# Prefix and schedule changes in a Mamba and mixture-of-experts kernel: z in the loop, near inputs on VectorE, deep inputs from step 12, one entry scan per group

## What was changed

- Start: `one_col` and the memsets of the windows' first columns come earlier on GpSimd; three warm-up matmuls in place of five; only the first of the two matmuls that spread the convolution's weights stays ahead of the transposes, the second goes behind the dt projections.
- z's two matmuls and ScalarE's two silus on them move from the prefix to step 1 of TensorE and step 7 of ScalarE.
- x_dbl goes to its own bank. ScalarE takes the three silus of u in another order, and does the softplus of `OWN` ahead of the window decays. The normalizing of the deep tiles, and the last subtraction of the split B, go from VectorE to GpSimd; the copy of `expert_rows` goes from VectorE to ScalarE's step 17.
- The B of the first group (states 15 to 12) isn't read back through DRAM: TensorE spreads it into PSUM straight from `x_dbl`, and VectorE makes `w_input` of that group from there, at step 0. B of state 15 for `OWN` is spread the same way.
- TensorE spreads B three states ahead, no longer two.
- The windows hold both halves side by side within a group, so that groups 1 to 3 take one scan instead of two.
- The deep dt on VectorE moves from step 13 to 11, the deep `w_dtu` on GpSimd from 14 to 12, the deep inputs from 15..19 to 13..17, the gating from 11 on to 12 on; TensorE's `gatesT` from 14 to 15, and its gate 2 and gate 3 from steps 19 and 20 to 17.

```diff
-AHEAD = 2
+AHEAD = 3
-WARM_UP = 5
+WARM_UP = 3
-PE_AT = {'x_dbl': 2, 'dt0': 4, ..., 'gatesT': 14, 'experts': (21, 21, 21, 21), 'flag': 30}
-ACT_AT = {'window1': 5, 'logits': 4, 'silu': 5, 'x_dbl': 10, 'dt': 13, ...}
-PE_FIRST = {'gate0': 16, 'gate1': 16, 'gate2': 19, 'gate3': 20}
-DVE_AT = {'route': 5, 'dt': 13, 'asked': 29, 'gate': (18, 18, 20, 21)}
-POOL_AT = {'window1': 2, 'window2': 5, 'gating': 11, 'dt': 14, 'window3': (15, 16, 17, 18, 19)}
+PE_AT = {'z0': 1, 'z1': 1, 'x_dbl': 3, 'dt0': 4, ..., 'gatesT': 15, 'experts': (21, 21, 21, 21), 'flag': 30}
+ACT_AT = {'window1': 5, 'logits': 2, 'silu': 7, 'x_dbl': 10, 'dt': 13, ...}
+PE_FIRST = {'gate0': 16, 'gate1': 16, 'gate2': 17, 'gate3': 17}
+DVE_AT = {'route': 5, 'dt': 11, 'asked': 29, 'gate': (18, 18, 20, 21)}
+POOL_AT = {'window1': 2, 'window2': 5, 'gating': 12, 'dt': 12, 'window3': (13, 14, 15, 16, 17), 'last_c': 24}
...
+        def both(buf, g):
+            return buf[:, DC * G_AT[g]:DC * G_AT[g + 1]].rearrange("p (h w) -> p h w", h=DC)
...
# GpSimd
+            pool.wait_ge(S["rstd_done"], 3)
+            for n in DEEP_TILES:
+                pool.tensor_scalar(normed(n), x_tok[:, n, :], mv[:, n, 0:1], rstd[:, n:n + 1],
+                                   ALU.subtract, ALU.mult).then_inc(S["deep_normed"], 1)
...
-            window_inputs(0)
+            pool.tensor_tensor(split_BC[LOW:P, :], rest_BC[LOW:P, :], split_BC[LOW:P, :], ALU.subtract).then_inc(S["BC_split"], 1)
...
# ScalarE
-            act.wait_ge(S["near_filled"], near("conv0"))
-            act.activation(u[:, 0, OWN], bu[0][:, :], ACT.Silu, bias=conv_b[:, 0:1]).then_inc(S["u_done"], 1)
             act.wait_ge(S["pool_tapped"], 2 * KCONV - 1)
...
-            for h in range(DC):
-                act.wait_ge(S["near_filled"], near("z%d" % h))
-                act.activation(zs[:, h, :], (post_bank, pre_bank)[h][:, :], ACT.Silu).then_inc(S["zs_done"], 1)
+            act.wait_ge(S["near_filled"], near("conv0"))
+            act.activation(u[:, 0, OWN], bu[0][:, :], ACT.Silu, bias=conv_b[:, 0:1]).then_inc(S["u_done"], 1)
...
+            softplus_log(soft_near[:, :, :], 1)
+            for h in range(DC):
+                softplus_log(soft[:, h, :], 2 + h)
...
             window_decays(0, 0)
-            act.activation(split_BC[MID:P, :], rest_BC[MID:P, :], ACT.Copy).then_inc(S["BC_mid"], 1)
-            for h in range(DC):
-                softplus_log(soft[:, h, :], 2 + h)
...
             decay(1)
+            act.activation(split_BC[MID:P, :], rest_BC[MID:P, :], ACT.Copy).then_inc(S["BC_mid"], 1)
...
# VectorE
-            dve.tensor_copy(expert_bf[GP:GK, :], expert_rows).then_inc(S["expert_done"], 1)
-            norm(DEEP_TILES, 3)
...
+            def near_input(h):
+                w = WIN[GROUPS[0][0]]
+                dtu_w = w_dtu[:, h, OWN0 - w:OWN0].rearrange("p (a w) -> p a w", a=1)
+                dve.tensor_tensor(group_view(w_input, h, 0)[:, :, 1:], dtu_w.broadcast_to([P, len(GROUPS[0]), w]),
+                                  spread[1][:, 0:len(GROUPS[0]) * w].rearrange("p (s w) -> p s w", w=w), ALU.mult).then_inc(S["w_input_near_done"], 1)
...
             def window_scan(g):
...
+                else:
+                    states = w_decay[:, DC * G_AT[g]:DC * G_AT[g + 1]]
+                    dve.tensor_tensor_scan(states, states, w_input[:, DC * G_AT[g]:DC * G_AT[g + 1]], 0.0,
                                            ALU.mult, ALU.add).then_inc(S["w_scanned"], 1)
...
+                if k == 0:
+                    dve.wait_ge(S["w_dtu_done"], 1)
+                    dve.wait_ge(S["near_filled"], near("B_near"))
+                    for h in range(DC):
+                        near_input(h)
...
# TensorE
-            for h, at in enumerate((bu[0], pre_bank)):
+            spread_conv_w(0, bu[0])
...
-            z_proj(0)
-            z_proj(1)
...
+            for n in range(len(GROUPS[0])):
+                w = WIN[GROUPS[0][n]]
+                ins = pe.matmul(spread[1][:, n * w:(n + 1) * w], pick_f[0:NS, n:n + 1].broadcast_to([NS, P]),
+                                x_dbl[0:NS, OWN0 - w:OWN0], start=True, stop=True)
+            ins.then_inc(S["near_filled"], 1)
...
+            spread_conv_w(1, post_bank)
+            pe.wait_ge(S["deep_normed"], len(DEEP_TILES))
+            for n, tile in enumerate(DEEP_TILES):
+                ins = pe.transpose(post_bank[:, n * P:(n + 1) * P], normed(tile), ident)
...
+                if item in ("z0", "z1"):
+                    bank, filled, drained, n = place(item)
+                    pe.wait_ge(drained, n - 1)
+                    pe.matmul(bank[:, :], w_z_s[:, int(item[1]) * P:(int(item[1]) + 1) * P], xnT[:, OWN], start=True, stop=True).then_inc(filled, 1)
```

More of the change, by code:

```diff
@@ L263, in mamba_moe_kernel @@
         N_LATE, N_CONSTS = 5, 4 + 2 * (NEAR_GROUPS + DEEP_STATES)
-        W_INPUTS = [DC * (g + 1) for g in range(NEAR_GROUPS)] + [DC * NEAR_GROUPS + DEEP_STATES]
+        W_INPUTS = [0] + [DC * g for g in range(1, NEAR_GROUPS)] + [DC * (NEAR_GROUPS - 1) + DEEP_STATES]
         def place(item):
@@ L271, in place @@
             return post_bank, S["post_filled"], S["post_drained"], post(item)
+        def both(buf, g):
+            return buf[:, DC * G_AT[g]:DC * G_AT[g + 1]].rearrange("p (h w) -> p h w", h=DC)
         def window(buf, h, s, ahead=0):
-            return buf[:, h, AT[s] + 1 - ahead:AT[s] + 1 + WIN[s]]
+            g = [n for n, states in enumerate(GROUPS) if s in states][0]
+            at = AT[s] - G_AT[g] + 1
+            return both(buf, g)[:, h, at - ahead:at + WIN[s]]
         def normed(tile):
@@ L536, in _ @@
             pool.memset(split_BC[:, :], 0.0).then_inc(S["split_zeroed"], 1)
-            pool.memset(one_col[:, :], 1.0).then_inc(S["zeroed"], 1)
+            for buf in (w_decay, w_input):
+                for g in range(NEAR_GROUPS):
+                    w = 1 + WIN[GROUPS[g][0]]
+                    pool.memset(both(buf, g).rearrange("p h (s w) -> p h s w", w=w)[:, :, :, 0:1], 0.0).then_inc(S["consts"], 1)
+                for s in GROUPS[DEEP]:
+                    pool.memset(both(buf, DEEP)[:, :, AT[s] - G_AT[DEEP]:AT[s] - G_AT[DEEP] + 1], 0.0).then_inc(S["consts"], 1)
+            pool.memset(gates[:, :, NE:NE + 1], 1.0).then_inc(S["consts"], 1)
             def inverse_deviation(first, n, tiles):
@@ L586, in window_inputs @@
                         b = B_deep[:, BD_AT[s]:BD_AT[s] + WIN[s]].rearrange("p (a w) -> p a w", a=1)
-                        pool.tensor_tensor(w_input[:, :, AT[s] + 1:AT[s] + 1 + WIN[s]], w_dtu[:, :, win],
+                        at = AT[s] - G_AT[DEEP] + 1
+                        pool.tensor_tensor(both(w_input, DEEP)[:, :, at:at + WIN[s]], w_dtu[:, :, win],
                                            b.broadcast_to([P, DC, WIN[s]]), ALU.mult).then_inc(S["w_input_done"], 1)
@@ L812, in _ @@
             act.wait_ge(S["dt_done"], 3)
+            act.wait_ge(S["x_dbl_done"], 2)
+            act.activation(split_BC[0:2 * NS, :], x_dbl[0:2 * NS, OWN], ACT.Copy).then_inc(S["BC_high"], 1)
             decay(1)
+            act.wait_ge(S["BC_rest"], 1)
+            act.activation(split_BC[MID:P, :], rest_BC[MID:P, :], ACT.Copy).then_inc(S["BC_mid"], 1)
             for k in range(2, STEPS):
@@ L925, in convolve @@
                     ins.then_inc(S["tapped"], 1)
+            norm(range(6, TILES), 2)
             dve.wait_ge(S["xT_done"], 2)
@@ L950, in _ @@
             own_v = (pre_bank, y[1])
+            dve.wait_ge(S["near_filled"], near("x_dbl"))
+            dve.tensor_scalar(x_dbl[:, OWN], spread[0][0:NX, :], 1.0, one_row, ALU.mult, ALU.add).then_inc(S["x_dbl_done"], 1)
             dve.wait_ge(S["near_filled"], near("dt_near"))
             absolute(soft_near[:, :, :], near_v)
-            dve.wait_ge(S["near_filled"], near("x_dbl"))
-            dve.tensor_scalar(x_dbl[:, OWN], bu[0][0:NX, :], 1.0, one_row, ALU.mult, ALU.add).then_inc(S["x_dbl_done"], 1)
             dve.wait_ge(S["BC_high"], 1)
-            dve.tensor_tensor(rest_BC[MID:P, :], bu[0][MID:P, :], split_BC[MID:P, :], ALU.subtract).then_inc(S["BC_rest"], 1)
+            dve.tensor_tensor(rest_BC[MID:P, :], spread[0][MID:P, :], split_BC[MID:P, :], ALU.subtract).then_inc(S["BC_rest"], 1)
+            dve.wait_ge(S["near_filled"], near("dt0"))
+            absolute(soft[:, 0, :], own_v[0][:, :])
             softplus(dt[:, :, NEAR], near_v, soft_near[:, :, :], 1)
[L958 to L963, removed]
+            dve.wait_ge(S["near_filled"], near("dt1"))
+            absolute(soft[:, 1, :], own_v[1][:, :])
             for h in range(DC):
@@ L984, in window_scan @@
             def window_scan(g):
-                ahead, last = AT[GROUPS[g][0]], AT[GROUPS[g][-1]] + 1 + WIN[GROUPS[g][-1]]
-                for h in range(DC):
-                    dve.wait_ge(S["w_decay_done"], DC * g + h + 1)
-                    dve.wait_ge(S["w_input_done"], W_INPUTS[g] - (DC - 1 - h if g != DEEP else 0))
```

(78 more changed lines are left out.)

97 lines of the change are left out of this document (43 added, 54 removed).

## The computation

```python
xn = layernorm(x)                       # x: 2 x 2048 x 128
u, z = split(xn @ W_in.T)               # 256 channels each
u  = silu(causal_conv4(u) + conv_b)
dt_r, B, C = split(u @ W_x.T)           # 8, 16, 16
dt = softplus(dt_r @ W_dt.T + b_dt)
A  = -exp(A_log)                        # 256 x 16
h[t] = exp(dt[t] * A) * h[t-1] + (dt[t] * u[t]) * B[t]     # 16 states a channel
y[t] = sum over states of h[t] * C[t]
mamba = ((y + u * D) * silu(z)) @ W_out.T
moe = sum of the 2 best of 8 experts (gelu, hidden 64), weighted by sigmoid gates, + a shared expert
out = x + mamba + moe
```

## Baseline

| | before |
|---|---|
| time, median of 3 (us) | 118.37 (118.28 to 118.53) |
| profiled execution's own time (us) | 118.08 |
| its span, slowest core (us) | 116.3 (cores: 113.0 to 116.3) |
| PE busy | 93.0 us, 80% |
| DVE busy | 96.4 us, 83% |
| ACT busy | 72.2 us, 62% |
| POOL busy | 73.1 us, 63% |

### Its profile

How to read it: one execution, slowest core, us unless ns; L and a number is a source line. 1 busy time by engine, 2 the same in 40 slices (tenths; PEclk the granted TensorE clock), 3 DMA queues, 4 the chain that set the end, 5 groups by cost and what they waited for, 6 DMA issues and landing times.

```text
span 116.3 us, 1156 instructions; the slowest of 8 cores (113.0 to 116.3 us)
## 1 busy us (share of the span) xinstructions
PE 93.0 (80%) x261; PEld 40.7 (35%) x261; DVE 96.4 (83%) x154; ACT 72.2 (62%) x177; POOL 73.1 (63%) x102
## 2 busy tenths in 40 slices
PE   3999999898899499959597288981999339977960
PEld 2435444433443123413232042320459213322850
DVE  0463594858999999999999999986499999999950
ACT  1303409899999988999558038999700299991000
POOL 4160796545409989644879999999960086666400
PEclk9999599999999999999999855599769955899999
DMA  1884000009796000799960003100000000000011
GB/s 37 218 235 158 15 0 0 2 19 115 190 230 226 3 0 3 82 116 154 387 221 11 0 0 130 51 0 0 0 0 6 0 0 3 3 0 0 0 48 56
DMA packets 6071, 7.90 MB, mean 68 GB/s; under 512 B 2092, under 2 KB 3587, under 8 KB 6060
## 3 DMA queue, kind: packets, MB, share of 16 engines
q1 hardware_dynamic: 5752, 7.39, 26.7%
q10 hardware_dynamic: 308, 0.39, 1.1%
HBM read 7.47 MB, written 0.31 MB: 67 GB/s over the span
## 4 chain that ended last, share of the span: by engine, by line
issue 31%; DVE 29%; PE 19%; POOL 14%; ACT 4%; POOLq 0%; DVEq 0%
DVE ring L999 8%; DVE bu L980 8%; POOL hc L669 6%; DVE w_decay L989 5%; PE bu L1103 5%; POOL w_input L587 4%; PE bu L1061 4%; PE bu L1120 1%; DVE dt L947 1%; DVE x_tok L855 1%; PE pre_bank L1263 1%; POOL gates L608 1%; PE y L1184 1%; PE bu L1106 1%; ACT w_decay L734 1%
## 5 line engine op out<-in xcount | busy, mean ns | idle before, releaser
L1184 PE MATMUL y<-hc,early_s 128*128 128x512 f32 x60 | 38.5, 746 | 16.0 <-POOL hc L669 15.8
L669 POOL TENSOR_TENSOR hc<-ring,C_all 128x512 f32<-128x512 f32 x30 | 37.8, 1274 | 20.1 <-DVE ring L999 20.0
L999 DVE TENSOR_TENSOR_SCAN ring<-ring,w_decay,bu 128x512 f32<-128x512 f32 x32 | 39.5, 1257 | 0.1
L1184 PEld LDWEIGHTS y<-hc,early_s 128*128 128x128 f32 x60 | 12.3, 228 | 34.7 <-POOL hc L669 29.4
L750 ACT ACTIVATE ring<-dt,early_s 128x512 f32<-128x512 f32 x32 | 20.7, 709 | 0.0
L980 DVE TENSOR_TENSOR bu<-dtu,spread 128x512 f32<-128x512 f32 x32 | 20.3, 677 | 0.0
L743 ACT ACTIVATE w_input<-dt,early_s 128x76 f32<-128x76 f32 (+7 forms) x32 | 12.7, 398 | 8.6 <-DVE w_decay L989 8.6
L989 DVE TENSOR_TENSOR_SCAN w_decay<-w_decay,w_input 128x228 f32<-128x228 f32 (+3 forms) x8 | 12.5, 1602 | 0.0
L734 ACT ACTIVATE w_decay<-dt,early_s 128x56 f32<-128x56 f32 (+7 forms) x32 | 10.2, 399 | 0.0
L1103 PE MATMUL bu<-gates_c 128*88 128x352 f32 x10 | 6.2, 802 | 1.8 <-POOL one_col L537 1.8
L587 POOL TENSOR_TENSOR w_input<-w_dtu,B_deep 128x264 f32<-128x264 f32 (+4 forms) x5 | 7.5, 1494 | 0.0
(11 more groups left out here) (184 smaller groups left out, 146.0 us busy)
## 6 DMA issues: line engine op xcount, KB each, us to landing
C_all<-BC_rows SPq DMA_DIRECT2D x8, 512.0 KB, 9.5
late_s<-late SPq DMA_DIRECT2D x1, 704.0 KB
B_near<-BC_rows SPq DMA_DIRECT2D x1, 392.0 KB, 9.0
B_deep<-BC_rows SPq DMA_DIRECT2D x1, 300.0 KB, 5.5
x_tok<-x SPq DMA_DIRECT2D x1, 256.0 KB, 4.1
out<-x_tok SPq DMA_DIRECT2D x2, 128.0 KB, 2.7
B_near<-BC_rows SPq DMA_DIRECT2D x1, 224.0 KB, 5.6
early_s<-early ACTq DMA_DIRECT2D x1, 192.0 KB, 3.9
```

Of the source, the lines that this page charges most:

```text
L669: pool.tensor_tensor(hc[:, k % HC_SLOTS, :], ring[:, k % RING, :], C_all[:, n % C_SLOTS, :], ALU.mult).then_inc(S["hc_done"], 1)
L999: dve.tensor_tensor_scan(ring[:, k % RING, :], ring[:, k % RING, :], bu[h][:, :], enters, ALU.mult, ALU.add).then_inc(S["h_done"], 1)
L1184: pe.matmul(y[k % DC][:, :], ident, hc[:, k % HC_SLOTS, :], start=False, stop=False, skip_group_check=True).then_inc(S["hc_used"], 1)
```

## A guess before measuring

VectorE was taken to bound the kernel from the loop's start: first scan about 4 us earlier, gate waits cancelling, 0.2 us from merged scans, so 118.37 - 4.2, about 114.2 us, range 112.0 to 116.7.

## Timing with the edit

Change in run time: +2.3%.

The changed kernel takes 120.91 us (median of 4 runs, 120.79 to 121.42), the kernel before 118.34 us on the same chip: 1.0231 times as long, with a 95% interval of 1.0197 to 1.0265. It is slower by 2.3%, where 4.2 us less was forecast. In some executions here the cores of one die had a lower granted clock and the time was longer (119.44 us for the kernel before, with a mean clock of 0.78 and 0.79 on two of them, against a median of 117.66); ratios and intervals here leave them out and the medians do not, so that the two can differ by some tenths of a percent.

The account below looks back on a forecast made before the run.

Parts of the forecast that it names:

- the time is the loop's start, VectorE's work and its few waits: Whole kernel: VectorE works almost without a gap once the loop begins at 31.13 us, so these three make the time.
- the warm-up, the second weight spread and z leave the path ahead of x_dbl, for 1.3 and 1.5 us: TensorE's prefix: fewer warm-ups and one spread less bring about 1.3 us, z's two projections gone about 1.5 us more.
- the way from x_dbl to the loop gets some 2 us shorter: Prefix, 8.6 us before: VectorE loses a 0.70 us subtraction and a 1.24 us wait; softplus leaves its place behind window decays.
- The near inputs: VectorE at step 0: they put some 0.7 us back, estimated from 0.64 us for one 512-wide input.
- The first scan: Start of the loop: its first scan should come about 4 us earlier.
- the wait at gate 0 (2 us) and the old gate waits cancel: Loop: deep work ahead of GpSimd's gating costs VectorE 2 us at gate 0; early gates 2 and 3 save 2.04 us.
- only one old wait, 2.04 us: Loop: the VectorE wait of 2.04 us that the early gates 2 and 3 were to remove.
- One scan in place of two: Loop, groups 1 to 3 on VectorE: merged scans, estimated at the last 0.2 us of the 4.2 us sum.

Follow-up runs that it names:

- after: The changed kernel, with the whole change made to the kernel before it: 120.91 us against 118.34 us, ratio 1.0231.
- before: The kernel without the change, measured on the same chip: 118.34 us.

## Afterwards

### Why the prediction was wrong

**The main cause.** The change was forecast to bring 4.2 us, and cost 2.6. Most of that loss is made by the new places of background work on three engines in the loop (TensorE, VectorE, GpSimd), together with one transfer. Three deep inputs (2.7 us in sum) now stand on GpSimd ahead of the end of the gating, besides the deep `w_dtu`, which stood there before too; the gating ended 4.9 us later (ScalarE took it up at 72.9 us, against 68.0). ScalarE stood 6.2 us at its step 18 for it, against 4.5 before, and VectorE waited 1.45, 2.19 and 1.42 us, 5.1 us in all. Put alone into the kernel before, these places made it 1.6% slower (119.56 us against 117.68). Undone in the changed kernel they gave back only 0.6%, since the C rows for steps 12 to 15 landed late; undone together with an earlier issue of those rows they gave back 1.8 of the 2.3% (ratio 1.0048, interval 1.0012 to 1.0084).

**That the time is the loop's start, VectorE's work and its few waits: right as a frame,** and it shows the error. The work fell by 2.1 us, the start came sooner, and the waits grew by more than both.

**That the warm-up, the second weight spread and z leave the path ahead of x_dbl, for 1.3 and 1.5 us: about right in sum, not in its parts.** x_dbl of the own tokens came 2.4 us sooner in the median core (18.71 us in place of 21.14), and 3.7 us when the slowest cores are compared (18.83 in place of 22.55). z's share was smaller: with z's move alone undone, x_dbl came 0.7 us later and the time did not change beyond its interval (ratio 1.0278, interval 1.0226 to 1.033, against 1.0231).

**That the way from x_dbl to the loop gets some 2 us shorter: wrong.** It took 9.15 us where it had taken 8.6. VectorE's own part did get shorter: it was ready at 25.75 us, 6.9 us after x_dbl, and then waited 2.23 us for the first spread of B. That spread stands on TensorE behind the deep transposes, and these behind ScalarE's copy of the convolution weights, which the change put behind four softplus passes. I had read VectorE's and ScalarE's lists from the rows, and not TensorE's new one. With four filler matmuls in TensorE's gap the granted clock stayed at 1.00 on six cores, and the wait was 0.82 us on them; no run moved the copy. The near inputs cost what I estimated (0.6 us against 0.7). The first scan came 2.55 us sooner on the slowest cores compared, 1.24 us in the median core, and not 4.

**That the wait at gate 0 (2 us) and the old gate waits cancel: wrong, and most of the loss.** Measured were 5.1 us of new waits against 2.7 of old. I had priced one wait on VectorE, and that one was sized well (2.19 us). But ScalarE's list is in order: behind the late gating stand the decays of steps 18 to 20 and ten window decays (4.3 us), which VectorE then lacked as well (1.45 and 1.42 us). I had also counted only one old wait, 2.04 us; another of 0.64 us stood at gate 2.

**Terms that the sum left out: the granted clock.** After TensorE's 3.1 us of idleness the granted clock was 0.50 to 0.59 on the eight cores from 24 to 31.1 us, where the kernel before had 0.81 to 1.00; the deep convolution's first half took 5.6 us on the profiled core, and 3.54 us on all eight with four filler matmuls in the gap. With those the clock of 22.5 to 31.1 us was 1.00 on six cores, and step 7 came 1.9 us sooner in the median core, but the kernel's time stayed (ratio 1.0215 against 1.0231). Its slowest core, 118.2 us, had a granted clock of 0.81 from 34 to 45 us, where all cores of the changed kernel had 1.00, and it still waited 6.3 us in three waits around gate 0; three cores at 1.00 in both stretches took 113.0 to 115.7 us. So those three cores were 1.7 to 5.2 us faster than in the changed kernel, and the slowest core did not get that. On top of the undone places and the early C rows the same matmuls gave 0.9%, to 0.9958. At the start the clock differed as well: from 8 to 13 us it was 0.50 to 0.66 on six cores of the changed kernel and 1.00 on two, where the kernel before had 0.72 to 0.83 on four and 1.00 on four. The own convolution, which begins there, took 4.3 us in the median core (3.60 to 5.03) against 3.7 (3.60 to 4.31) before. No run changed the warm-up alone.

**One scan in place of two: no run shows the last 0.2 us of the 4.2 in the sum.** It was my estimate. Where GpSimd met the scans little (about 0.1 us, group 1), the one scan took 1.43 us and the two together 1.48. The entry scan of group 3 took 6.05 us in place of 7.57 (median core), but the merging made little of that: the second of the two old scans, which met no GpSimd work, took 3.08 us for half the width. With the deep places put back and the C rows early, on the same merged scan, it took 6.98. Against that, the comparison of the exponents took 1.86 us in place of 0.30 on six of the eight cores. The last section shows both.

**What stays open.** Even with places, C rows and clock mended the kernel is 0.4% faster, not 3.5%: its first scan comes 1.6 us sooner in the median core, and not 4. Its profiled execution, 115.74 us, is the shortest of eleven, and no core's mean granted clock was under 0.88 in it. In each of the other ten, of 116.42 to 118.17 us, at least one core had 0.78 to 0.82; only the one was profiled, and what gives these cores the lower clock is not known.

### What to carry to other kernels

Where background work is put at steps of several in-order engines, price a move by following each engine's whole list behind the item that comes late, to every consumer of what stands there; the wait that is seen first is one of several. Two delays on one engine can cover each other, as the late C rows (2.91 us) and the deep `w_dtu` did on GpSimd, so that undoing one gives little back: if undoing the suspect gives less than it cost alone, look for the wait that appears in its place. A gain at the start was lost where the engine that feeds the loop did not follow it (x_dbl 2.4 us sooner, the second pair's inputs 1.1 us later); look there for idle gaps first.

### What the runs showed of the hardware

Some VectorE and GpSimd instructions took longer here when they overlapped. In the kernel before, the first of the two entry scans of group 3 met two GpSimd products (83.76 to 86.3 us) and took 4.56 us, the second met none and took 3.08, together 7.56; in after, GpSimd had nothing to do meanwhile:
```profile
84.67 7.56 DVE L989 TENSOR_TENSOR_SCAN w_decay<-w_decay,w_input 128x1417 f32<-128x1417 f32 x2
```
```profile
87.30 6.06 DVE L1008 TENSOR_TENSOR_SCAN w_decay<-w_decay,w_input 128x2834 f32<-128x2834 f32 x1
```
The other way round, a GpSimd product that takes 1.27 us elsewhere met the merged scan of group 2 and took 2.52 us (67.43 us in after), and one that began under the merged scan of group 3, in the kernel with the places back and the C rows early, took 7.0 us on six of the eight cores. The 32-element comparison of after began at 106.37 us under the third of four GpSimd products without a gap and ended at 108.23, 0.05 us behind the end of the fourth (108.18):
```profile
103.23 4.95 POOL L678 TENSOR_TENSOR hc<-ring,C_all 128x512 f32<-128x512 f32 x4
```
On all sixteen cores of the two profiles the comparison ended 0.05 us behind the end of a GpSimd product: of the one that was running in before (0.30 us) and on two cores of after (0.6 us), of the next one on the other six (1.86 us). No run here changed that alone, so for the comparison it is a reading of the trace, not shown by an experiment.
